# Mix stage of a two-layer kernel: the gate product y * silu(z) moved from VectorE to a ScalarE copy and a GpSimd product

### What is the reference?

```python
def step(h, inp):
    da, dbu, c = inp
    h = da * h + dbu
    y = jnp.einsum('bdn,bn->bd', h, c)
    return (h, y)
...
y = jnp.moveaxis(ys, 0, 1)
y = y + ut * D_param
out_z = y * jax.nn.silu(z)
return jnp.einsum('bld,ed->ble', out_z, out_proj_w)
```

### What was edited?

In all batches but the last ScalarE copies the finished sum of a channel block from PSUM into a row buffer of two slots (`take_y`, after the decays of the fifth piece of the next block), and GpSimd multiplies it by silu(z) (`gate_y`, nine pieces behind the block's end). The seed of the next block waits for ScalarE's copy, the output projection for GpSimd's product. In the last batch VectorE gates as before (`gate_last`).

```diff
--- before.py
+++ after.py
@@ -67,6 +67,8 @@
 
 
 GATE = 2
+GATE_ACT, GATE_POOL = 4, 9
+YS = 2
 
 
 PE_AT = {"turn_x": (-1, -1), "x": (1, 3, 5, 7), "bc": 13, "dt": (15, 15, 17, 17), "z": (19, 19, 23, 23), "turn_quant": (25, 25)}
@@ -974,6 +976,7 @@
         work = buf("work3", [P, WS, 2, SEQ])
         absmax = buf("absmax", [P, TT * NBLK, 2])
         inv_scale = buf("inv_scale", [P, TT * NBLK])
+        y_rows = buf("y_rows", [P, YS, SEQ])
         quant_t = buf("quant_t", [P, 2, KD, SEQ])
 
         ps = ctx.enter_context(nc.psum_tensor("ps3", [P, 8, SEQ], F32))
@@ -1027,6 +1030,8 @@
         state_ready = sem("state_ready")
         read_ready = sem("read_ready")
         summed = sem("summed")
+        y_taken = sem("y_taken")
+        gated = sem("gated")
         y_ready = sem("y_ready")
         scale_ready = sem("scale_ready")
         scaled = sem("scaled")
@@ -1187,6 +1192,14 @@
                     pool.drain()
                     nc.gpsimd.memset(delta[:, c, 0:1], RESET).then_inc(du_ready, 1)
 
+                def gate_y(b, c):
+                    pool.wait_ge(y_taken, b * DC + c + 1)
+                    if b:
+                        pool.wait_ge(sz_ready, b)
+                    else:
+                        pool.wait_ge(z_taken, DC)
+                    nc.gpsimd.tensor_tensor(sz[:, b % 2, c, :], y_rows[:, (b * DC + c) % YS, :], sz[:, b % 2, c, :], ALU.mult).then_inc(gated, 1)
+
                 def drive(b, q):
                     c, k, h, n = q // PER_CHUNK, q % PER_CHUNK // 2, q % 2, b * PIECES + q
                     g = b * DC + c
@@ -1224,6 +1237,10 @@
                 pool.wait_ge(taps_ready, 1)
                 for n in range(BATCH * PIECES):
                     drive(n // PIECES, n % PIECES)
+                    if n >= GATE_POOL + PER_CHUNK and (n - GATE_POOL) % PER_CHUNK == 0:
+                        c = (n - GATE_POOL) // PER_CHUNK - 1
+                        if c // DC < BATCH - 1:
+                            gate_y(c // DC, c % DC)
                     for f, at in chains(n):
                         if at == POOL_AT["gather"]:
                             pool.drain()
@@ -1332,6 +1349,12 @@
                     act.wait_ge(out_done, b * HALVES + h + 1)
                     nc.scalar.activation(x2[:, b % XS, 2 * h:2 * h + 2, :], ps[:, bank, :].rearrange("p (t d) -> p t d", d=DM),
                                          ACT.Copy).then_inc(out_copied, 1)
+
+                def take_y(b, c):
+                    act.wait_ge(summed, (b * PIECES + (c + 1) * PER_CHUNK) // 2)
+                    if b * DC + c >= YS:
+                        act.wait_ge(gated, b * DC + c - YS + 1)
+                    nc.scalar.activation(y_rows[:, (b * DC + c) % YS, :], ps[:, YB, :], ACT.Copy).then_inc(y_taken, 1)
 
                 def decay(b, q):
                     c, k, h, n = q // PER_CHUNK, q % PER_CHUNK // 2, q % 2, b * PIECES + q
@@ -1380,6 +1403,10 @@
                 for n in range(BATCH * PIECES):
                     b, q = n // PIECES, n % PIECES
                     decay(b, q)
+                    if n >= GATE_ACT + PER_CHUNK and (n - GATE_ACT) % PER_CHUNK == 0:
+                        c = (n - GATE_ACT) // PER_CHUNK - 1
+                        if c // DC < BATCH - 1:
+                            take_y(c // DC, c % DC)
                     for h in range(HALVES):
                         if b and q == OUT_COPY[h]:
                             copy_out(b - 1, h, TB[h])
@@ -1475,12 +1502,10 @@
                     dve.wait_ge(state_ready, m + 1)
                     nc.vector.tensor_tensor(work[:, n % WS, i, :], state(m), bc[:, k, 1, :], ALU.mult).then_inc(read_ready, 1)
 
-                def gate_y(b, c):
+                def gate_last(c):
+                    b = BATCH - 1
                     dve.wait_ge(summed, (b * PIECES + (c + 1) * PER_CHUNK) // 2)
-                    if b:
-                        dve.wait_ge(sz_ready, b)
-                    else:
-                        dve.wait_ge(z_taken, DC)
+                    dve.wait_ge(sz_ready, b)
                     nc.vector.tensor_tensor(sz[:, b % 2, c, :], ps[:, YB, :], sz[:, b % 2, c, :], ALU.mult).then_inc(y_ready, 1)
 
                 def quantise_weights():
@@ -1523,7 +1548,8 @@
                     scan(2 * n)
                     if n > PER_CHUNK and (n - GATE) % PER_CHUNK == 0:
                         c = (n - GATE) // PER_CHUNK - 1
-                        gate_y(c // DC, c % DC)
+                        if c // DC == BATCH - 1:
+                            gate_last(c % DC)
                     for f, at in chains(n):
                         if at == DVE_AT["statistics"]:
                             statistics(f)
@@ -1540,7 +1566,7 @@
                     scan(2 * n + 1)
                     read(2 * n)
                 read(2 * BATCH * PIECES - 1)
-                gate_y(BATCH - 1, DC - 1)
+                gate_last(DC - 1)
 
             @block.tensor
             def _(pe):
@@ -1573,8 +1599,10 @@
                     nc.tensor.matmul(ps[:, bank, :], dt_w[:, c * P:(c + 1) * P], dt_low[:, :], start=True, stop=True).then_inc(dt_done, 1)
 
                 def seed(b, c):
-                    if c or b:
-                        pe.wait_ge(y_ready, b * DC + c)
+                    if b == BATCH - 1 and c:
+                        pe.wait_ge(y_ready, c)
+                    elif b or c:
+                        pe.wait_ge(y_taken, b * DC + c)
                     nc.tensor.matmul(ps[:, YB, :], d_diag[:, c, :], u[:, (b * DC + c) % US, :], start=True, stop=False)
 
                 def sum_states(k):
@@ -1650,7 +1678,7 @@
                     for t in range(TT):
                         if b and q == OUT_PROJ[t]:
                             if t == 0:
-                                pe.wait_ge(y_ready, b * DC)
+                                pe.wait_ge(gated, b * DC)
                                 pe.wait_ge(w_copied, 1)
                                 pe.wait_ge(quant_copied, b * KD)
                                 if b + 1 < BATCH:
@@ -1664,13 +1692,13 @@
                         if b == BATCH - 1 and q == LAST_OUT[t]:
                             if t == 0:
                                 pe.wait_ge(out_copied, b * HALVES)
-                            pe.wait_ge(y_ready, b * DC + 2)
+                            pe.wait_ge(y_ready, 2)
                             if t % 2 == 0:
                                 out_bias(TB[t // 2])
                             out_known(b, t, TB[t // 2])
                             out_gated(b, t, TB[t // 2], range(2))
                         if b == BATCH - 1 and q == LAST_GATED[t]:
-                            pe.wait_ge(y_ready, b * DC + 3)
+                            pe.wait_ge(y_ready, 3)
                             out_gated(b, t, TB[t // 2], range(2, 3))
                     for f, at in chains(n):
                         for k in range(KD):
@@ -1717,7 +1745,7 @@
                     if n and n % 2 == 0:
                         sum_states(n // 2 - 1)
                 sum_states(BATCH * PIECES // 2 - 1)
-                pe.wait_ge(y_ready, BATCH * DC)
+                pe.wait_ge(y_ready, DC)
                 for t in range(TT):
                     out_gated(BATCH - 1, t, TB[t // 2], range(3, DC))
```

### What did one profiled run look like?

The page is one execution under the profiler, slowest core; times in us unless marked ns, Lnnn a source line. Parts: engine busy times, 40 slices in busy tenths (PEclk is TensorE's granted clock), DMA queues, the critical chain, the costliest instruction groups (busy, mean ns, idle before and its releaser), DMA issues. The chain is left out here.

```text
span 2075.2 us, 22191 instructions
## 1 busy us (share of the span) xinstructions
PE 1676.9 (81%) x6664; PEld 750.3 (36%) x6664; DVE 1507.7 (73%) x2248; ACT 1019.6 (49%) x1552; POOL 944.7 (46%) x680
## 2 busy tenths in 40 slices
PE   7388999999999999999767759688695959778466
PEld 7252534435262535435223214133241414223122
DVE  6436464654546464655333999999999999999998
ACT  3015334352625334352525675757566575756533
POOL 2710000000000000000156998988889898888863
PEclk9998989898998989898978769688796968778566
DMA  5563543516363533515124232433334233341420
GB/s 188 200 107 103 90 130 59 129 60 96 106 106 103 89 129 62 138 50 95 35 87 163 93 122 86 143 127 118 122 108 162 75 130 112 123 149 55 162 91 11
DMA packets 103188, 223.83 MB, mean 108 GB/s; under 512 B 12769, under 2 KB 65122, under 8 KB 99410
## 3 DMA queue, kind: packets, MB, share of 16 engines
q1 hardware_dynamic: 100050, 214.69, 37.3%
q0 software_dynamic: 3072, 8.37, 1.2%
HBM read 169.56 MB, written 53.48 MB: 107 GB/s over the span
## 5 line engine op out<-in xcount | busy, mean ns | idle before, releaser
L1470 DVE TENSOR_TENSOR_SCAN ps<-ps,work 128x512 f32<-128x512 f32 x512 | 623.5, 1218 | 44.5 <-POOL work L1199 34.8
L1199 POOL TENSOR_TENSOR work<-rep,bc 128x1024 f32<-128x1024 f32 x256 | 600.2, 2365 | 97.5 <-PE ps L1586 80.1
L1345 ACT ACTIVATE ps<-rep,a_neg 128x512 f32<-128x512 f32 x512 | 343.8, 686 | 264.0 <-DVE work L1476 257.2
L710 DVE TENSOR_REDUCE m<-ps 128x1 f32<-128x512 f32 x512 | 328.2, 686 | 166.5 <-PE ps L816 163.5
L633 ACT ACTIVATE prob<-ps 128x1024 f32<-128x1024 f32 x256 | 257.4, 1021 | 226.9 <-PE ps L840 225.0
L1476 DVE TENSOR_TENSOR work<-ps,bc 128x512 f32<-128x512 f32 x512 | 344.3, 673 | 0.0
L1586 PE MATMUL ps<-work,pick 128*32 128x512 f32 x1024 | 181.9, 792 | 167.8 <-DVE work L1476 167.7
L574 POOL TENSOR_TENSOR m_parts<-m,nil 128x16 bf16<-128x16 f32 x32 | 7.0, 220 | 611.0 <-DVE m L710 611.0
L1561 PE MATMUL ps<-xn_t,in_taps 128*128 128x510 f32 (+3 forms) x512 | 238.9, 623 | 10.1 <-ACT xn_t L1269 9.4
L816 PE MATMUL ps<-k_st,q_st 96*128 96x512 bf16 x512 | 202.3, 440 | 34.3 <-DVE m L710 24.9
L840 PE MATMUL ps<-q_st,k_st 99*128 99x512 bf16 x512 | 168.5, 427 | 0.7
(11 more groups left out here) (181 smaller groups left out, 2068.8 us busy)
## 6 DMA issues: line engine op xcount, KB each, us to landing
rep<-rep_rows SPq DMA_DIRECT2D x128, 512.0 KB, 6.4
w<-in_w SPq DMA_DIRECT2D x32, 1024.0 KB
bc<-bc_rows SPq DMA_DIRECT2D x32, 512.0 KB, 4.7
rep_rows<-inputs SPq DMA_DIRECT2D x32, 512.0 KB, 5.4
qk_parts<-parts SPq DMA_DIRECT2D x96, 128.0 KB
q_st<-qk_parts SPq DMA_DIRECT2D x96, 128.0 KB, 9.9
k_st<-qk_parts SPq DMA_DIRECT2D x96, 128.0 KB, 11.0
dispatch<-zeros SPq DMA_DIRECT2D x4, 1280.0 KB, 10.6
```

The lines of the kernel that those rows point to most:

```text
L710: nc.vector.tensor_reduce(m[:, g % 2, qt, 2 * pair + i:2 * pair + i + 1], ps[:, S0 + i, :], AX.X, ALU.max).then_inc(s_reduced, 1)
L1199: nc.gpsimd.tensor_tensor(work[:, n % WS, :, :], rep[:, g % RS, 2 * h:2 * h + 2, 1, :], bc[:, k, 0, :].unsqueeze(1).broadcast_to([P, 2, SE ...
L1345: nc.scalar.activation(state(m), rep[:, g % RS, 2 * h + i, 0, :], ACT.Exp, scale=a_neg[:, c, 2 * h + i, k:k + 1]).then_inc(decay_ready, 1)
L1470: nc.vector.tensor_tensor_scan(state(m), state(m), work[:, n % WS, i, :], 0.0, ALU.mult, ALU.add).then_inc(state_ready, 1)
```

### How long did it take before?

| | before |
|---|---|
| median of three runs | 2071.17 us (2068.81 to 2076.09) |
| profiled execution, its time | 2077.0 us |
| its span | 2075.2 us |
| VectorE busy, whole span | 1507.7 us (73%) |
| TensorE matmul busy | 1676.9 us (81%) |
| ScalarE busy | 1019.6 us (49%) |
| GpSimd busy | 944.7 us (46%) |
| scan on VectorE (512) | 1218 ns each |
| read of the states, VectorE (512) | 673 ns each |
| decay on ScalarE (512) | 686 ns each |
| drive on GpSimd (256) | 2365 ns each |

### Faster or slower?

Change in run time: +1.3%.

| | before | after |
|---|---|---|
| median | 2073.63 us (4 runs) | 2099.28 us (4 runs, 2096.42 to 2105.94) |
| ratio to before, 95% interval | | 1.0131 [1.0114, 1.0147] |
| span of the profiled execution | 2075.2 us | 2094.6 us |
| VectorE busy, whole span | 1507.7 us | 1501.8 us |
| GpSimd busy | 944.7 us | 977.9 us |

A forecast was written before the change was run, and what follows sets the result against it. VectorE sets the mix stage's pace but does not bind everywhere: in a batch's first half the chain runs through TensorE. From 2071 us, less 9 for gates, plus 4 for the later seed: 2066 us, range 2050 to 2084.

The forecast's parts named there:

- VectorE's relief: Mix stage: 28 gates of 0.677 us leave VectorE; two of a batch lie on its chain, bringing 9 us.
- How late the seed would be: Seed waiting for ScalarE's copy after the fourth piece's decays: about 3 us later than y was gated.
- Where VectorE had already delayed TensorE this is harmless: Seeds where TensorE already ran behind VectorE: the copy's delay of about 3 us costs nothing there.
- at most 1 us a batch: Batch's start: about 1 us of the later seed reaches taps and chain, at most 7 us over seven batches.
- runs far enough ahead for its gate to wait for nothing: GpSimd in the mix stage: despite its added products it stays ahead, so its gate waits for nothing.
- rise of 4.5 us in 130: GpSimd's busy time in the mix stage rises by about 4.5 us per 130, to 118.
- The rival that was named: Critical taps: whole 3 us reach seven batches, 21 us against 9 gained, ending at 2083 us; no separate chance given.

### Why was the prediction wrong?

**The main cause.** The change lost 26 us because the seed of a channel block (the TensorE product that begins the block's sum), and with it every sum after it, waits for ScalarE's copy, which comes about 3 us behind the place where VectorE used to gate. GpSimd's drives (the products that feed VectorE's scans) wait for the buffer slots that these sums free. GpSimd is then late: it reaches the addition of the expert rows after VectorE wants the result, and its drives run where VectorE's tensor_scalars used to find it idle. In the traces the wait for the addition cost 20.5 us, 11.5 of them with the late seed alone, and the pieces with the tensor_scalars grew by 15.4 us, 5.5 of them with the late seed alone; the rest needed GpSimd's products as well. With the copy moved one piece earlier, and all else of the change in place, the kernel took 2068.2 us in place of 2099.3. With the copy and the late seed alone added to the kernel before, it took 2094.2 us against 2072.7.

**What VectorE's relief would be worth: the size nearly right, the split not.** The prediction took 28 gates of 0.677 us and let only two of the four in a batch count, since in the first part TensorE leads. The trace of the changed kernel has 0.6, 0.6 and 0.55 us gained at three gates, one of them in the first part, and nothing at the one of piece 10, where a wait for a decay took its place: 1.75 us a batch against 1.35 forecast.

**How late the seed would be: right.** The forecast said the copy would come about 3 us behind the old gate, from the decays that ScalarE can only write after VectorE's reads. (It counts pieces from 0; its "fourth piece" is the fifth.) The seeds of the third and fourth block start 4.9 and 5.3 us after their piece's first scan, against 1.85 us before: 3.1 and 3.4 us.

**"Where VectorE had already delayed TensorE this is harmless": this step failed.** It looked for damage only at the batch's start, at the taps (the convolution's products on TensorE). It put at most 1 us a batch there and took 4 of these 7 us without a reason for the 4. There the first block's seed moved by 0.5 us in the mean. Pieces 14 and 15, where the chain through the taps reaches VectorE, grew by 0.83 us a batch and 5.5 us in all, and by 0.80 us a batch with the late seed alone: this term was about the right size. The larger harm came from the third and fourth block, where TensorE has time enough but GpSimd, behind it, has not. TensorE's idle time before a seed was taken for room; it is room for TensorE, not for the engine that waits for its sums.

**GpSimd "runs far enough ahead for its gate to wait for nothing": true, and the wrong question.** The product waited 0.0 us, and behind the stage's start no drive was late for a scan (they ended at least 2.6 us ahead). The forecast's rise of 4.5 us in 130 spreads the 36 us of products over the whole last 1055 us; four products in a batch of 119 us are 5.6 us in 130. But GpSimd's order holds other work with other deadlines. The expert addition stands behind the 28th drive of a batch, and VectorE wants it in the 26th piece. Before, it ended 0.9 to 1.6 us ahead of that. With the late seed alone VectorE waited 1.7 to 1.9 us there, with the products as well 3.1 to 4.0 us. The statistics' piece takes 7.9 to 8.8 us in place of 4.73 in each of six batches, the largest part of the loss. The products alone, put into the kernel before, were covered by that room (2074.1 against 2072.7 us); on top of the late seed they cost 13 us (2099.3 against 2085.8 with the product cut to one column), about half of it at this addition and half in the next term. With the addition moved one piece earlier its wait was gone, but 13.0 of the 20.5 us came back as waits for decays, through ScalarE's normalisation, which also needs GpSimd.

**A term that the prediction did not have.** Two tensor_scalar instructions of VectorE became longer, and the pieces with them by 1.66 and 0.81 us a batch, because GpSimd, later against VectorE than it was, runs drives where it used to pause. In one batch the one on 32 elements took 0.18 us in the kernel before and 1.79 in the changed one. In every kernel here it ended 0.04 to 0.05 us behind the end of the drive that it met, however little of that drive was left: from the second batch on it took 0.5 to 1.0 us with the product cut to one column, and 0.77 us with the addition earlier. The Trainium skill, page "VectorE: DVE Perf Modes", section "Mode 2×_2P — use both read ports for one tensor", says that a tensor_scalar within SBUF can use both read ports, which fits this, as does the lock told of by the page "SBUF — State Buffer" of the Trainium skill. No run here moved this instruction alone, so its share is read from the traces, not isolated. Its piece grew by 8.2 us over the changed kernel, by 0.2 us with the late seed alone and by 1.5 us with the products alone. In the kernel with the earlier copy, where the seeds were nearly in time again, it still grew by 8.3 us, so this part does not hang on the late seed; it goes far to explain why that kernel came only to 2068.2 us.

**The rival that was named.** The prediction's slower way, 2083 us, let the whole 3 us of the later seed reach TensorE's taps in seven batches. It had the right first link, the whole 3 us, and the wrong second one: the first block's seed came only 0.5 us later, and the larger harm went through GpSimd. The sum of 2066 us and the range up to 2084 both missed because of it.

**What stays open.** The 0.83 us at pieces 14 and 15 come with the late seed (0.80 us with it alone). The chain of waits leads there through the seeds of the first and the second block of a batch; how much each of the two adds was not isolated.

### What carries over to other kernels?

An engine that waits is not proof that a later release is free: follow what it releases, and in the next engine's program order look for the work with the least room, which need not be the bulk work (here an addition with 1 us to spare behind drives that ended at least 6 us ahead of their scans). When work moves from the pacing engine to one that stands at another place in the pipeline, the place of the new instruction is worth more than its duration: one number, the copy's place, moved this kernel by 31 us, more than the 19 us that the gates could give. Test two suspects together and apart, since they may use up the same room: 28 products cost nothing alone and 13 us on top of the late seed. And count in how many batches an instruction stands at all, and look at each of them: a mean over batches hides that one of them has no such work.

### What did the runs show of the hardware?

- A VectorE tensor_scalar on 128x32 f32 took 0.18 us while GpSimd paused, and 0.3 to 2.2 us when it met a GpSimd product on 128x1024 f32 (2.35 us each): it ended 0.04 to 0.05 us behind the end of that product in each of the seven kernels. One on 128x1024 int32 took 0.69 us at the least, and 2.01 us in six batches of the changed kernel, where it ended 0.55 us behind the end of the drive that it met. VectorE's scans and reads, which go on beside GpSimd's drives all the time, kept their 1217 and 671 ns.
- GpSimd is held up as well: the drive that came next to VectorE's tensor_scalar on 128x1024 int32 took 2.81 us in place of 2.35.
